# GpSimd's adds, scalings and casts moved behind two VectorE joints, and the rope's sum taken from PSUM by halves, in an eight-core vision tower

## The chip, the cores and the metric

The kernel runs on the 8 cores of one Trainium2 chip, one program on all of them, each with its own slice of the batch. The metric is the device time in microseconds (us) of the slowest core. Names of engines: PE is TensorE, DVE is VectorE, ACT is ScalarE, POOL is GpSimd, SP is SyncE, which here only issues DMAs.

## The reference

32 images of 224x224 become 1025 tokens of 64 channels (a class token and 1024 patches of 7x7). Two blocks follow, each `h = h + f(layernorm(h))` twice over. What matters here, cut down:

```python
h = h + gated_attention(layernorm(h))       # a gate: silu(g), group norm of one channel each
h = h + mixture_of_depths(layernorm(h))     # top 511 of 1025 tokens of an image through an MLP
h = h + rnn_over_images(layernorm(h))       # tanh recurrence whose step is the image
z = layernorm(h)                            # the last block's input
q, k = q * cos + rotate_half(q) * sin, k * cos + rotate_half(k) * sin      # rope
att = softmax(causal(q @ k.T / 4)); x = z + (att @ v) @ wo.T
out = x + sum_e weight_e * ((silu(f @ w1_e.T) * (f @ w3_e.T)) @ w2_e.T)    # f = rmsnorm(x), 2 of 8 experts
h = h + out
```

## The kernel before, in words

Channels lie on the partitions, two halves of an image's tokens on partitions 0 to 63 and 64 to 127, so that one image is a tile of 128 partitions by 2x257 (128x514). The recurrence runs over images, so each core carries all 32 images up to it and only its own 4 behind it. Each engine has its program written out by hand, and the engines meet at semaphores (`wait_ge`, `then_inc`).

**The front (`front_phase`, from L129).** Three times (n = 0, 1, 2) a layer norm is taken: squares, PE averages them for 16 images at once into a root tile, ACT takes ln and exp (`root`, L310), and `cut3` (L317) splits the root on DVE into three bf16 parts: a cast (L324), a scalar_tensor_tensor (L326), a cast (L328) and another scalar_tensor_tensor (L330), each counted in `split[n]`. Only then can PE spread a root over an image's partitions (`spread_it`, L345, its matmuls at L95 or L361) and DVE scale the image by it (`scale`, L377), reading the spread root from PSUM. For n = 1 the second 16 images are cut at L905 of DVE's program (`cut3(dve, 1, 1)`), between scalings of the first and of the second 16. Meanwhile PE follows a written order, `BETWEEN` (L118): router products (`w`, L561), spreads (`s`), the product of the roots with the router (`r`, L571); the three spreads after `r` are the first of the second 16 images.

Beside it POOL adds the normed images to the residual stream (L843 to L846): images 0 to 15 (`NXP`), one after another, each once its scaling and the router's four of its group are done. ACT and DVE use the sums in the perceptron stage that follows (`x_is_added`, L231), the rest of the images are added by DVE.

**The perceptron** starts with `widen` (L602) when DVE has scaled the last image; DVE runs the top-511 search beside it, from L925.

**The back (`back_phase`, L1056).** First block: PE projects q, k and v of an image by halves (`plain`, two PSUM pairs, L95 and L1465; `turned`, one PSUM pair, L1472), DVE multiplies the plain half by cos (L1551) and the turned half by sin (L1553), and adds the two whole products in SBUF (L1556). q and k are then split in three bf16 parts by ACT (L1501, L1506) and POOL (L1578, L1580); SP stores the parts to memory (`store`, L1396) and loads them back as stacks (`load`, L1402: 12 DMAs each), in the order store 0, load 0, store 1, store 2, load 1, store 3. Behind its last split POOL multiplies the four images by their last root (L1585, `x_normed`) and runs `prepare` (L1043): a cast of the experts' spreading matrix (L1046) and two scalings of the experts' weights (L1049). At the front of this block POOL has memsets and two casts of masks (L1442 to L1452).

Second block: attention. A first pass takes the maximum of each row of scores: PE products, DVE reductions from PSUM (L1781), and `join` (L1784) for each third of an image: small reductions (L1789 to L1793), a negated bf16 copy (L1797), its cast back (L1801) and the remainder (L1802). PE turns the result (L1611), ACT copies it (L1728), SP writes it into the q stack (`tops`, L1415), and the scores of that third can start (L1650). For the first image ACT waits ahead of its copies until all four stores have landed (L1719 to L1721). The four images run by a list that `steps` (L1167) builds; `r` in it is the division: DVE (L1828), then three POOL products (L1863, L1864, L1866). The maxima of the next image are taken ahead, among the scores of the present one.

Third block: the experts, for which PE waits until `prepare` has counted three (`E["scaled"]`).

Of the kernel before, what the change touches and what calls it, by code (L numbers as in the profile page):

```python
# [8 lines left out]
ALU = mybir.AluOpType  # L9
# [12 lines left out]
BO = B // NCORES  # L22
# [3 lines left out]
CH = 257  # L26
HP = 2 * CH
# [8 lines left out]
TC, NTC = 342, 3  # L36
# [81 lines left out]
BETWEEN = (("w", 2), ("s", 2), ("v", 1), ("w", 2), ("s", 4), ("w", 2), ("r", 1), ("s", 3), ("w", 1), ("s", 3), ("w", 1), ("s", 10))  # L118
NSEL = 4
NXP = 16  # L120
BITS = 31
PAIRS = BITS // 2
NSTEP = 1 + 1 + PAIRS + 2
# [5 lines left out]
def front_phase(nc, P, A, R, XO, HN, V4, whole, qkv, cst, sel_rows):  # L129
# [5 lines left out]
    with ExitStack() as c:  # L135
# [85 lines left out]
        def stream(r):  # L221
            return R[:, r, :, :] if own(r) else HC[:, r, :, :]
# [191 lines left out]
        with nc.Block() as block:  # L414
# [422 lines left out]
            @block.gpsimd  # L837
            def _(pool):

                for r in range(LATE[1]):  # L840
                    square_early(pool, r, 1)

                for i in range(NXP):  # L843
                    pool.wait_ge(normed[1], i + 1)
                    pool.wait_ge(w_fours, i // TILES_ + 1)
                    nc.gpsimd.tensor_tensor(stream(i), stream(i), XN[:, i, :, :], op=ALU.add).then_inc(x_added, 1)  # L846
                for r in range(BO):
                    pool.wait_ge(hid_swapped, 2 * r + 2)
                    pool.wait_ge(own_ready, 2 * r + 1)
                    nc.gpsimd.tensor_tensor(R[:, r, :, :], R[:, r, :, :], hid[r], op=ALU.add).then_inc(h_added, 1)  # L850
# [177 lines left out]
def expert_weights(nc, P, c, A):  # L1028


    ws = [P.sb(c, f"ex_w{n}", [128, NTL * 128]) for n in range(2)]
    w2 = P.sb(c, "ex_w2", [128, NTL, D])
    spread = P.sb(c, "ex_spread", [128, NTL * 128], BF16)
    ln2 = P.sb(c, "ln2", [128, 1])
    with ExitStack() as cc:
        plain = P.sb(cc, "ex_spread_plain", [128, NTL * 128])
    hu = [P.sb(c, f"ex_hu{n}", [128, 2, CH]) for n in range(6)]
    h4 = [P.sb(c, f"ex_out{n}", [128, 2, CH]) for n in range(2)]
    ex_in, scaled = P.sem("ex_in"), P.sem("ex_scaled")
    loads = [(ws[0][:], A["ex_w1"]), (ws[1][:], A["ex_w3"]), (ln2[:], A["ln2"]), (plain[:], A["spread"]),  # L1040
             (w2[:].rearrange("p t m -> p (t m)"), A["ex_w2"])]

    def prepare(pool):  # L1043

        pool.wait_ge(ex_in, 16 * len(loads))
        nc.gpsimd.tensor_copy(spread[:], plain[:]).then_inc(scaled, 1)  # L1046
        pool.wait_ge(scaled, 1)
        for m in range(2):
            nc.gpsimd.tensor_scalar(ws[m][:], ws[m][:], ln2[:, 0:1], None, ALU.mult).then_inc(scaled, 1)  # L1049
            pool.wait_ge(scaled, 2 + m)  # L1050

    return {"hu": hu, "h4": h4, "ws": ws, "w2": w2, "spread": spread, "ln2": ln2,
            "loads": loads, "in": ex_in, "scaled": scaled, "prepare": prepare}


def back_phase(nc, P, A, H3, XO, HN, V4, qkv, cst, E, parts_d, out_d, out_stored):  # L1056
# [3 lines left out]
    NQK = (NH + NKV) * HD  # L1060
    NR = HD * NT + 2
    TQ = TC // TB
    with ExitStack() as c:
# [65 lines left out]
        down, y_read = P.sem("ex_down"), P.sem("ex_y_read")  # L1129
        NXU = 2 * NTL  # L1130
        LAST_O, LAST_VAR, LAST_LOGITS = 2, 4, (5, 7)
        TURN_AT = {36 + 4 * k: RT + k for k in range(BO - RT)}


# [250 lines left out]
        with nc.Block() as block:  # L1385
# [71 lines left out]
            def _(pe):  # L1457

                for i in range(BO):
# [3 lines left out]
                    for h in range(2):  # L1463
                        n = 2 * i + h
                        if i >= 1:  # L1465
                            pe.wait_ge(cos_done, n - 1)
                            pe.wait_ge(v_copied, n - 1)
                        mm2(nc, plain[h], wq[:, h, 0, :], HN[:, i]).then_inc(plain_ready, 1)
                        if n >= 1:
# [16 lines left out]
            def _(act):  # L1486
# [8 lines left out]

                def first_part(i):

                    act.wait_ge(sum_done, i + 1)
                    if i >= 2:
                        act.wait_ge(stored[i % 2], PARTS_OUT * (i // 2))  # L1500
                    nc.scalar.activation(part[i % 2][:, 0, :], qc[i % 2][:], ACT.Copy).then_inc(p1_done, 1)  # L1501
# [33 lines left out]
            def _(dve):  # L1535
# [6 lines left out]
                for i in range(BO):  # L1542
                    k = i % 2
                    if i >= 2:
                        dve.wait_ge(p3_done, i - 1)
                    for h in range(2):
                        n, s = 2 * i + h, slice(HP * h, HP * h + HP)
                        qc_h, qs_h, cos_h, sin_h = (x[:, s].rearrange("p (c n) -> p c n", c=2) for x in (qc[k], qs[k], cos, sin))

                        dve.wait_ge(plain_ready, n + 1)  # L1550
                        nc.vector.tensor_tensor(qc_h, plain[h][0:NQK, :, 0:CH], cos_h, ALU.mult).then_inc(cos_done, 1)  # L1551
                        dve.wait_ge(turned_ready, n + 1)
                        nc.vector.tensor_tensor(qs_h, turned[0:NQK, :, 0:CH], sin_h, ALU.mult).then_inc(sin_done, 1)  # L1553
                    dve.wait_ge(cos_done, 2 * i + 2)
                    dve.wait_ge(sin_done, 2 * i + 2)
                    nc.vector.tensor_tensor(qc[k][:], qc[k][:], qs[k][:], ALU.add).then_inc(sum_done, 1)  # L1556
                    if i + 2 < BO:
                        normalise(i + 2)
                    if i == BO - 1:
# [13 lines left out]
            def _(pool):  # L1573
# [5 lines left out]
                    pool.wait_ge(p2_done, i + 1)  # L1579
                    nc.gpsimd.tensor_tensor(part[k][:, 2, :], qs[k][:], part[k][:, 1, :], op=ALU.subtract).then_inc(p3_done, 1)  # L1580

                pool.wait_ge(h_normed, BO - 1)
                for i in range(BO):
                    pool.wait_ge(rooted, BO + i)
                    nc.gpsimd.tensor_tensor(XO[:, i, :, :], XO[:, i, :, :], V4[:, i, :, :], op=ALU.mult).then_inc(x_normed, 1)  # L1585
                E["prepare"](pool)


            @block.tensor
            def _(pe):  # L1590
# [23 lines left out]

                def before():

                    pe.wait_ge(cos_done, 2 * BO)
                    pe.wait_ge(v_copied, 2 * BO)
                    pe.wait_ge(sin_done, 2 * BO)
                    pe.wait_ge(masks_cast, 2)  # L1620
# [224 lines left out]
            def _(pool):  # L1845
# [11 lines left out]
                def image(i):  # L1857
                    for kind, q in ORDER[i]:
                        if kind == "r" and not absent(i, kind, q):
# [4 lines left out]
                            nc.gpsimd.tensor_tensor(rec[x], rec[x], yv[x], op=ALU.mult).then_inc(newton, 1)  # L1864
                            pool.wait_ge(newton, 2 * (NTC * i + q) + 2)
                            nc.gpsimd.tensor_tensor(yn[x], rec[x], lden[x], op=ALU.mult).then_inc(y_normed, 1)  # L1866
                        elif kind == "residual":
                            residual(q)

# [336 lines left out]
```

## Time and profile before

| what | value |
|---|---|
| median of 3 runs | 771.17 us (765.59, 771.17, 772.15) |
| the profiled execution's own time | 775.54 us |
| its span on the slowest core (core 3) | 773.5 us |
| spans of the eight cores | 756.8 to 773.5 us |
| busy on core 3: PE, DVE, ACT, POOL | 87%, 70%, 52%, 18% |
| mean granted TensorE clock on core 3 | 0.929 of full speed |

The span runs from the first to the last instruction of a core; the device time of the same execution is 2.0 us above it. The times in rows count from the start of the span. In a timeline row stand the start, the time from the first start to the last end, the engine, the line, the operation, what it writes and reads, and how many were merged; in square brackets the idle time of the engine before it and who ended that. Rows merged with x4 or more overlap their neighbours a little.

### The profile page before, as it was taken

How to read it: one execution, taken by the hardware profiler on the slowest of the kernel's cores; microseconds unless marked ns; L12 is line 12 of the kernel's file. 1: busy time of each engine (PE TensorE's matmuls, PEld its weight loads, DVE VectorE, ACT ScalarE, POOL GpSimd, SP SyncE). 2: the span in 40 equal slices, each digit the busy share in tenths (PEclk: the TensorE clock that was granted, in tenths of full speed). 3: DMA queues.
4: the chain of work that ended last, by engine and by line, in shares of the span. 5: the costliest groups of instructions: out<-in, count | busy, mean ns of one | idle time of the engine just before them, and what ended most of it. 6: DMA issues, size and time to landing. Idle time of an engine off the chain costs nothing. (4 is left out here: it accounts for less than half of the span.)

```text
span 773.5 us, 20426 instructions; the slowest of 8 cores (756.8 to 773.5 us)
## 1 busy us (share of the span) xinstructions
PE 669.3 (87%) x8600; PEld 372.0 (48%) x8600; DVE 539.9 (70%) x1020; ACT 399.1 (52%) x683; POOL 136.4 (18%) x118
## 2 busy tenths in 40 slices
PE   3777898789999998998775998999899789899997
PEld 2323543347776554455552444454444355555553
DVE  1465777766689844556885887888723669988886
ACT  1444344328888787676443465554465453333332
POOL 0000454730000000004747111211132100000000
PEclk9977998979999999999975999999976799999999
DMA  5440000000025422000692040400000000000000
GB/s 157 160 147 1 1 3 1 2 1 3 3 64 160 158 58 69 1 3 5 194 142 50 12 54 1 63 2 2 1 1 1 2 2 3 15 3 16 3 16 15
DMA packets 17994, 30.79 MB, mean 40 GB/s; under 512 B 6144, under 2 KB 7968, under 8 KB 16992
## 3 DMA queue, kind: packets, MB, share of 16 engines
q1 hardware_dynamic: 17328, 28.44, 14.8%
q8 instruction: 68, 1.11, 0.6%
q10 hardware_dynamic: 576, 1.05, 0.4%
q14 instruction: 22, 0.18, 0.1%
HBM read 25.87 MB, written 3.55 MB: 38 GB/s over the span
## 5 line engine op out<-in xcount | busy, mean ns | idle before, releaser
L1781 DVE TENSOR_REDUCE mx<-pair 114x1 f32<-114x456 f32 (+3 forms) x188 | 108.1, 608 | 35.2 <-PE pair L1604 16.7
L1762 ACT ACTIVATE prob<-pair 128x684 f32<-128x684 f32 (+5 forms) x144 | 82.9, 597 | 66.7 <-PE pair L1653 44.1
L784 ACT ACTIVATE shared<-front_ps,b 128x514 f32<-128x514 f32 x128 | 82.8, 687 | 41.2 <-issue 20.7
L1971 ACT ACTIVATE V<-pair 128x514 f32<-128x514 f32 x88 | 52.8, 600 | 94.7 <-PE pair L1885 94.7
L1885 PE MATMUL pair<-HN,ex_w 64*64 64x257 f32 x1408 | 99.5, 396 | 1.7 <-DVE ex_hu L2002 1.2
L1601 PE MATMUL pair<-k_stack,q_stack 96*114 96x456 bf16 (+3 forms) x240 | 75.6, 352 | 10.9 <-DVE mx L1781 5.8
L602 PE MATMUL front_ps<-XN,w 64*64 64x257 f32 x1024 | 75.8, 393 | 2.5 <-DVE XN L377 1.3
L2002 DVE TENSOR_TENSOR ex_hu<-V,pair 128x514 f32<-128x514 f32 x88 | 60.6, 688 | 13.9 <-PE pair L1885 8.6
L1885 PEld LDWEIGHTS pair<-HN,ex_w 64*64 64x64 f32 x1408 | 47.2, 135 | 44.3 <-DVE ex_hu L2002 30.6
L1650 PE MATMUL pair<-q_stack,k_stack 98*128 98x342 bf16 (+8 forms) x288 | 61.9, 288 | 7.4 <-DMA q_stack<-nmT 3.1
L2014 DVE TENSOR_TENSOR ex_hu<-ex_hu,pair 128x514 f32<-128x514 f32 x88 | 60.8, 691 | 6.0 <-PE pair L1885 3.2
L620 PE MATMUL front_ps<-shared,w2c 64*64 64x257 f32 x896 | 61.5, 383 | 0.1
L1904 PE MATMUL pair<-ex_hu,ex_w 64*64 64x257 f32 x704 | 54.7, 380 | 5.6 <-DVE ex_out L1991 5.4
L377 DVE TENSOR_TENSOR XN<-HC,front_ps 128x514 f32<-128x514 f32 x64 | 42.7, 688 | 23.7 <-PE front_ps L95 12.4
L1601 PEld LDWEIGHTS pair<-k_stack,q_stack 96*114 96x114 bf16 x240 | 32.5, 141 | 47.4 <-DVE mx L1781 34.7
L602 PEld LDWEIGHTS front_ps<-XN,w 64*64 64x64 f32 x1024 | 42.1, 136 | 20.3 <-ACT shared L784 6.5
L1667 PE MATMUL pair<-prob,v 128*32 128x342 f32 (+8 forms) x576 | 49.6, 418 | 0.0
L266 POOL TENSOR_TENSOR XO<-HC 128x514 f32<-128x514 f32 x28 | 29.1, 1066 | 107.6 <-ACT HC L392 84.0
L620 PEld LDWEIGHTS front_ps<-shared,w2c 64*64 64x64 f32 x896 | 33.7, 132 | 17.3 <-ACT XN L799 7.4
L1650 PEld LDWEIGHTS pair<-q_stack,k_stack 98*128 98x128 bf16 (+1 forms) x288 | 27.5, 105 | 27.3 <-ACT prob L1762 9.3
L850 POOL TENSOR_TENSOR R<-R,XN 128x514 f32<-128x514 f32 x4 | 5.1, 1275 | 193.9 <-DVE XN L998 193.9
L1863 POOL TENSOR_TENSOR lden<-two,lden 128x342 f32<-128x342 f32 x12 | 10.9, 912 | 155.0 <-DVE lden L1828 155.0
(243 smaller groups left out, 1235.3 us busy)
## 6 DMA issues: line engine op xcount, KB each, us to landing
V<-sel_rows SPq DMA_DIRECT2D x64, 128.5 KB, 3.5
XN<-in_patches SPq DMA_DIRECT2D x16, 393.5 KB
q_stack<-parts_d SPq DMA_DIRECT2D x24, 128.5 KB, 4.7
parts_d<-part SPq DMA_DIRECT2D x12, 192.8 KB, 7.8
k_stack<-parts_d SPq DMA_DIRECT2D x24, 64.2 KB, 4.9
ex_w<-in_ex_w SPq DMA_DIRECT2D x2, 704.0 KB, 6.6
out<-ex_out ACTq DMA_DIRECT2D x4, 257.0 KB, 2.7
XN<-in_pick SPq DMA_DIRECT2D x1, 1024.0 KB, 8.2
```

The costliest lines, as they stand in the source:

```text
L602: last = nc.tensor.matmul(S[n % 2][rows(z), h, 0:CH], w1[rows(h), 128 * m + 64 * z:128 * m + 64 * z + 64], XN[rows(h), i, q, :], start=Tru ...
L620: last = nc.tensor.matmul(S[2][rows(h), q, 0:CH], (w2 if own(x) else w2c)[rows(z), m, :], gelu_out[rows(z), x % 2, m, q, h, :], start=turn ...
L784: nc.scalar.activation(gelu_out[:, i % 2, m, q, :, :], S[(4 * i + k) % 2][:, :, 0:CH], ACT.Gelu_apprx_tanh, bias=b1[:, m:m + 1]).then_inc( ...
L1601: last = nc.tensor.matmul(to, Q[g][0:HD * NT, h, TB * t:TB * t + TB], K[g][0:HD * NT, h // 2, s:s + w], start=True, stop=not edge)
L1650: last = nc.tensor.matmul(slot[0:m, z, 0:w], K[i % 3][:, kv, SB * s:SB * s + m], Q[i % 3][:, 2 * kv + z, t0:t0 + w], start=True, stop=not ...
L1762: nc.scalar.activation(prob[(u // 2) % 3][0:m, 2 * kv:2 * kv + 2, 0:w], ps[n % 2][0:m, :, 0:w], ACT.Exp, scale=0.25).then_inc(expd, 1)
L1781: nc.vector.tensor_reduce(out, places[(NU * x + n) % len(places)][0:TB, 0:nh * w].rearrange("p (h n) -> p h n", h=nh), axis=AX.X, op=ALU.m ...
L1885: last = nc.tensor.matmul(out[64 * c:64 * c + 64, h, 0:CH], w[64 * h:64 * h + k, 128 * t + 64 * c:128 * t + 64 * c + 64], x[64 * h:64 * h ...
L1904: last = nc.tensor.matmul(yp[64 * h:64 * h + 64, q, 0:CH], w2[64 * z:64 * z + 64, t, :], hu[2 * (tile % 3) + q][64 * z:64 * z + 64, h, :], ...
L1971: nc.scalar.activation(sl[n % 2][:], gp[:, :, 0:CH], ACT.Silu).then_inc(silu_done, 1)
L2002: nc.vector.tensor_tensor(buf[:], sl[n % 2][:], up[:, :, 0:CH], ALU.mult).then_inc(gated, 1)
L2014: nc.vector.tensor_tensor(buf[:], buf[:], wp[:, :, 0:CH], ALU.mult).then_inc(weighted, 1)
```

## The change

Three things, all on who works when, with the same result.

In the front, POOL's add of image 5 waits until the second root is split (`split[1]` at 8).

In the first back block, the cos product is written over the plain half in PSUM instead of into `qc`; the sum is taken by halves, from PSUM and the sin product, the first half between cos and sin of the second. PE's next plain product and ACT's first part wait for the sums instead of the cos products.

POOL's last-root product of the four images waits until ACT has copied the turned maxima of two thirds (`nm_copied` at 2), and `prepare` is given out piece by piece behind POOL's division steps number 2, 3 and 4.

```diff
+REST_AT = 5
...
                     pool.wait_ge(w_fours, i // TILES_ + 1)
+                    if i == REST_AT:
+                        pool.wait_ge(split[1], 8)
                     nc.gpsimd.tensor_tensor(stream(i), stream(i), XN[:, i, :, :], op=ALU.add).then_inc(x_added, 1)
...
-    def prepare(pool):
-
-        pool.wait_ge(ex_in, 16 * len(loads))
-        nc.gpsimd.tensor_copy(spread[:], plain[:]).then_inc(scaled, 1)
-        pool.wait_ge(scaled, 1)
-        for m in range(2):
+    def prepare(pool, m):
+
+        if m == 2:
+            pool.wait_ge(ex_in, 16 * len(loads))
+            nc.gpsimd.tensor_copy(spread[:], plain[:]).then_inc(scaled, 1)
+        else:
             nc.gpsimd.tensor_scalar(ws[m][:], ws[m][:], ln2[:, 0:1], None, ALU.mult).then_inc(scaled, 1)
-            pool.wait_ge(scaled, 2 + m)
...
+        PREPARE_AT = {2: 2, 3: 0, 4: 1}
...
                         if i >= 1:
-                            pe.wait_ge(cos_done, n - 1)
+                            pe.wait_ge(sum_done, n - 1)
...
-                    act.wait_ge(sum_done, i + 1)
+                    act.wait_ge(sum_done, 2 * i + 2)
...
+                    def add_turned(h):
+
+                        dve.wait_ge(cos_done, 2 * i + h + 1)
+                        dve.wait_ge(sin_done, 2 * i + h + 1)
+                        nc.vector.tensor_tensor(qc_h[h], qs_h[h], plain[h][0:NQK, :, 0:CH], ALU.add).then_inc(sum_done, 1)
+
                     for h in range(2):
...
+                        n, in_bank = 2 * i + h, plain[h][0:NQK, :, 0:CH]
                         dve.wait_ge(plain_ready, n + 1)
-                        nc.vector.tensor_tensor(qc_h, plain[h][0:NQK, :, 0:CH], cos_h, ALU.mult).then_inc(cos_done, 1)
+                        nc.vector.tensor_tensor(in_bank, in_bank, cos_h[h], ALU.mult).then_inc(cos_done, 1)
+                        if h == 1:
+                            add_turned(0)
                         dve.wait_ge(turned_ready, n + 1)
-                        nc.vector.tensor_tensor(qs_h, turned[0:NQK, :, 0:CH], sin_h, ALU.mult).then_inc(sin_done, 1)
-                    dve.wait_ge(cos_done, 2 * i + 2)
-                    dve.wait_ge(sin_done, 2 * i + 2)
-                    nc.vector.tensor_tensor(qc[k][:], qc[k][:], qs[k][:], ALU.add).then_inc(sum_done, 1)
+                        nc.vector.tensor_tensor(qs_h[h], turned[0:NQK, :, 0:CH], sin_h[h], ALU.mult).then_inc(sin_done, 1)
+                    add_turned(1)
...
-                pool.wait_ge(h_normed, BO - 1)
+                pool.wait_ge(nm_copied, 2)
                 for i in range(BO):
                     pool.wait_ge(rooted, BO + i)
                     nc.gpsimd.tensor_tensor(XO[:, i, :, :], XO[:, i, :, :], V4[:, i, :, :], op=ALU.mult).then_inc(x_normed, 1)
-                E["prepare"](pool)
...
-                    pe.wait_ge(cos_done, 2 * BO)
+                    pe.wait_ge(sum_done, 2 * BO)
...
                             nc.gpsimd.tensor_tensor(yn[x], rec[x], lden[x], op=ALU.mult).then_inc(y_normed, 1)
+                            if NTC * i + q in PREPARE_AT:
+                                E["prepare"](pool, PREPARE_AT[NTC * i + q])
```

## Rows read from the trace of the kernel before

**Rows 1.** Page, busy us (share of span) and instructions of each engine.
```profile
PE 669.3 (87%) x8600; PEld 372.0 (48%) x8600; DVE 539.9 (70%) x1020; ACT 399.1 (52%) x683; POOL 136.4 (18%) x118
```

**Rows 2.** Timeline of core 3 around the second split.
```profile
146.10 16.10 POOL L846 TENSOR_TENSOR HC<-HC,XN 128x514 f32<-128x514 f32 x12
...
147.97 0.93 DVE L324 CAST rstd_part<-rstd 128x514 bf16<-128x514 f32 x1
...
149.13 2.00 PE L571 MATMUL front_ps<-rstd,own_row 128*128 128x257 f32 x8
...
152.02 1.64 DVE L330 SCALAR_TENSOR_TENSOR rstd_thirds<-rstd_part,less,rstd_rest 128x514 bf16<-128x514 bf16 x1
...
153.72 0.62 PE L95 MATMUL front_ps<-rstd_thirds,pick 128*128 128x257 bf16 x4 [2.58 <-DVE rstd_thirds L330]
154.15 2.08 DVE L377 TENSOR_TENSOR XN<-HC,front_ps 128x514 f32<-128x514 f32 x3 [0.49 <-PE front_ps L95]
...
166.19 5.07 PE L602 MATMUL front_ps<-XN,w 64*64 64x257 f32 x40 [1.32 <-DVE XN L377]
```

**Rows 3.** Timeline of core 3, DVE: the first split, with POOL idle.
```profile
49.05 0.43 DVE L324 CAST rstd_part<-rstd 128x514 bf16<-128x514 f32 x1 [1.33 <-ACT rstd L315]
...
50.77 0.76 DVE L330 SCALAR_TENSOR_TENSOR rstd_thirds<-rstd_part,less,rstd_rest 128x514 bf16<-128x514 bf16 x1
```

**Rows 4.** Timeline of core 3, PE: two router groups of equal size.
```profile
155.43 1.94 PE L561 MATMUL front_ps<-HC,wr 128*32 128x257 f32 x16
...
158.60 1.08 PE L561 MATMUL front_ps<-HC,wr 128*32 128x257 f32 x16
```

**Rows 5.** Busy by stretch: length, PE, PEld, DVE, ACT, POOL, clock, DMA share, GB/s.
```profile
156.00:158.00 2.00, 2.00 (x20) 0.76 (x13) 0.27 (x2) 0.00 (x0) 2.00 (x3) 0.50 0.00 0
```

**Rows 6.** Instructions of line L1556: ns min/median/max, first and last start.
```profile
L1556 DVE TENSOR_TENSOR qc<-qc,qs x4: 1226/1414/2330, 369.9 to 390.6; 96x1028 f32<-96x1028 f32 x4
```

**Rows 7.** Timeline of core 3: first split of q and k, and the fourth's.
```profile
374.15 2.13 POOL L1578 TENSOR_TENSOR qs<-qc,part 96x1028 f32<-96x1028 f32 x1 [0.26 <-POOL mask L1452]
...
399.15 1.06 ACT L1501 ACTIVATE part<-qc 96x1028 bf16<-96x1028 f32 x1 [8.24 <-DMA parts_d<-part]
```

**Rows 8.** Timeline of core 3 around the first image's second join.
```profile
409.20 2.77 DVE L1797 TENSOR_SCALAR nmh<-mx 114x12 bf16<-114x12 f32 x1
...
410.58 1.36 POOL L1046 CAST ex_spread<-ex_spread_plain 128x1408 bf16<-128x1408 f32 x1
412.04 7.78 POOL L1049 TENSOR_SCALAR ex_w<-ex_w,ln 128x1408 f32<-128x1408 f32 x2
413.16 0.78 ACT L1728 ACTIVATE nmT<-pair 8x342 bf16<-8x342 f32 x2 [4.92 <-PE pair L1611]
...
416.12 0.44 PE L1650 MATMUL pair<-q_stack,k_stack 98*128 98x342 bf16 x1 [3.09 <-DMA q_stack<-nmT]
```

**Rows 9.** DMAs of the parts, core 3, 405 to 412: issues, and time to landing.
```profile
L1400 SPq DMA_DIRECT2D parts_d<-part x3: 417/422/422, 405.5 to 406.4; - x3
...
DMA to landing us min/median/max: 5.9/6.5/6.8
```

**Rows 10.** Timeline of core 6: the first image's first copy and first scores.
```profile
408.93 0.44 ACT L1728 ACTIVATE nmT<-pair 8x342 bf16<-8x342 f32 x1 [4.88 <-DMA parts_d<-part]
...
413.37 0.45 PE L1650 MATMUL pair<-q_stack,k_stack 98*128 98x342 bf16 x1 [0.58 <-issue]
```

**Rows 11.** Timeline of core 3 at division step 2.
```profile
475.60 0.92 POOL L1866 TENSOR_TENSOR yn<-rec,lden 128x342 f32<-128x342 f32 x1
475.86 0.68 DVE L1797 TENSOR_SCALAR nmh<-mx 114x12 bf16<-114x12 f32 x1
...
477.60 0.31 PE L1601 MATMUL pair<-k_stack,q_stack 96*114 96x228 bf16 x1 [0.70 <-DVE mx L1781]
```

**Rows 12.** Timeline of core 3 at division step 3.
```profile
485.35 0.72 DVE L1802 SCALAR_TENSOR_TENSOR nm<-mx,nmh 114x12 f32<-114x12 f32 x1
486.13 0.91 POOL L1866 TENSOR_TENSOR yn<-rec,lden 128x342 f32<-128x342 f32 x1
```

More of the change, by code:

```diff
@@ L1545, in _ @@
                         dve.wait_ge(p3_done, i - 1)
+                    qc_h, qs_h, cos_h, sin_h = ([x[:, HP * h:HP * h + HP].rearrange("p (c n) -> p c n", c=2) for h in range(2)]
+                                                for x in (qc[k], qs[k], cos, sin))
+                    def add_turned(h):
+                        dve.wait_ge(cos_done, 2 * i + h + 1)
+                        dve.wait_ge(sin_done, 2 * i + h + 1)
+                        nc.vector.tensor_tensor(qc_h[h], qs_h[h], plain[h][0:NQK, :, 0:CH], ALU.add).then_inc(sum_done, 1)
                     for h in range(2):
-                        n, s = 2 * i + h, slice(HP * h, HP * h + HP)
-                        qc_h, qs_h, cos_h, sin_h = (x[:, s].rearrange("p (c n) -> p c n", c=2) for x in (qc[k], qs[k], cos, sin))
+                        n, in_bank = 2 * i + h, plain[h][0:NQK, :, 0:CH]
                         dve.wait_ge(plain_ready, n + 1)
-                        nc.vector.tensor_tensor(qc_h, plain[h][0:NQK, :, 0:CH], cos_h, ALU.mult).then_inc(cos_done, 1)
+                        nc.vector.tensor_tensor(in_bank, in_bank, cos_h[h], ALU.mult).then_inc(cos_done, 1)
+                        if h == 1:
+                            add_turned(0)
                         dve.wait_ge(turned_ready, n + 1)
-                        nc.vector.tensor_tensor(qs_h, turned[0:NQK, :, 0:CH], sin_h, ALU.mult).then_inc(sin_done, 1)
-                    dve.wait_ge(cos_done, 2 * i + 2)
-                    dve.wait_ge(sin_done, 2 * i + 2)
-                    nc.vector.tensor_tensor(qc[k][:], qc[k][:], qs[k][:], ALU.add).then_inc(sum_done, 1)
+                        nc.vector.tensor_tensor(qs_h[h], turned[0:NQK, :, 0:CH], sin_h[h], ALU.mult).then_inc(sin_done, 1)
+                    add_turned(1)
                     if i + 2 < BO:
```

## The prediction

> **What bounds the kernel now.** I read the busy line of the page first: PE is busy 87% of the span, POOL 18% [rows 1]. So a change on POOL and DVE pays only where PE stands idle behind one of them, and the chain of waits and the timeline are read for such places. There are two sorts in the diff's reach.
>
> The first is the second split of the root. On core 3 the four DVE instructions run from 147.97 to 152.02 + 1.64 = 153.66, which is 5.69 us, while POOL's adds run in one unbroken stretch from 146.10 to 162.20; PE ends its router root at 149.13 + 2.00 = 151.13 and then idles 2.58 until the split is through [rows 2]. The first split, with POOL idle, takes 50.77 + 0.76 - 49.05 = 2.48 [rows 3]. The reader is to see that the same four instructions cost 3.2 us more beside POOL.
>
> The second is `join`. Its small negation L1797 lasts 2.77 on core 3, through POOL's stretch of multiplications and up to within 0.1 us of the next POOL start (412.04) [rows 8]; at division step 2 it takes 0.68 and ends as POOL's product ends (476.54 against 476.52) [rows 11]; at step 3 L1802 has 0.72 and again POOL's product follows at once [rows 12]. So these small DVE instructions get through only between two of POOL's.
>
> **The front, priced.** With POOL's sixth add waiting for the split, POOL has at most 5 adds to do before it; each takes 16.10 / 12 = 1.34 (rows of a merged stretch), and these five are started as their images come and are through by about the cut's start. The cut then takes 2.48 and ends at 150.45. PE does not start there: its router root ends at 151.13. So of the 3.2 us that DVE saves, PE gets 153.72 - 151.13 = 2.6, the rest has nothing to move: **-2.6**.
>
> The gap has a second price. After it, in 156 to 158, the granted clock is 0.50, that is the 1.2 GHz level [rows 5], and the router group there takes 1.94, where its equal later takes 1.08 [rows 4]. Before the clock fell PE had stood idle 2.58 us. Without that gap I take the group at the higher level: **-0.9** (1.94 - 1.08 = 0.86). Bounds: 0, if the fall has another cause, and -1.7, if the smaller groups of that stretch gain as much again.
>
> What is queued behind POOL's new wait: 11 adds. From 150.5 at 1.34 each they end at about 165.2, instead of 162.2. The first who need those sums are ACT and DVE in the perceptron, which starts at 166.19 [rows 2], about 3.5 earlier after the change, at 162.7; its order takes the images from the first on, which are long added. DVE scales meanwhile from PSUM at 2.08 / 3 = 0.69 each beside POOL's adds today, so they are not slowed [rows 2]. What is new is that POOL's last two adds lie under the first instructions of the top-511 search on DVE, which comes with the perceptron. One of these can be held up by one add: 0 to +1.34; I take 0, since PE has the perceptron's matmuls to run meanwhile. If that cover were gone it would cost 1.3.
>
> **The rope, priced.** Four whole sums (1.23 to 2.33, median 1.41 [rows 6]) become eight halves, of which one per image stands behind the last product: half of the median is 0.7, so 0.6 to 1.2 would be saved per image by DVE, and more where a POOL instruction stretched the sum. A product written into PSUM does not stand in the trace; the nearest row is L377, which reads PSUM and SBUF at 0.69 for a larger tile [rows 2]; if it cost twice that, the two products of an image would take back 1.4. The path here is not DVE: for the first image POOL's split at 374.15 is released by POOL's own mask cast, not by ACT's part, and for the fourth ACT's first part waits 8.24 for the landing of a store [rows 7]. An earlier sum therefore waits in front of the same POOL casts and DMAs. PE's new wait (on the sums, not the cos products) holds its next plain product back by about a half sum, 0.7, behind which stand v and the turned product; the same slack covers it. I take **0**, with bounds -1.7 (one sum's worth of a long 2.33 less a half sum, if the stores start as much earlier) and +1.4.
>
> **The last-root product and the matrix cast, moved out of the first join.** The 2.77 us of L1797 shrink to a few tenths. But on core 3 the next link, ACT's first copy, waits for the landing of the fourth store: issued until 406.4, landing 6.7 later or so, 413.1 [rows 9], and the copy starts at 413.16 [rows 8]. So core 3 gains **0**. From the copy to PE's first scores there are 416.12 - 413.16 = 2.96. On core 6 the copy starts at 408.93, held by a landing, and the scores only at 413.37 [rows 10]: 413.37 - 408.93 - 2.96 = 1.48 are the join's and go. Over the eight cores, worked out so, the gain is 0, 0, 0.58, 0.83, 0.92, 1.12, 1.30 and 1.48, a mean of 0.78. Bounds: 0 to -2.6 (nearly the whole of L1797). The four products themselves start a few us later and are wanted only when the residual of an image is added, tens of us on: 0. No DMA is issued by what moves; SP's queue is not passed.
>
> **The three pieces behind division steps 2, 3, 4.** They are the cast of 1.36 and two scalings of 7.78 / 2 = 3.89 [rows 8]. Step 2: POOL's yn ends at 476.52, and DVE's L1797 has been waiting since 475.86 for just that [rows 11]. If POOL goes straight into the cast, as it does today between its products, L1797 is let in only at 476.52 + 1.36 = 477.88, that is 1.34 later than its 476.54. Behind it stand the casts of the join and three reductions of scores, and PE already waits 0.70 for these, so it lands on PE: **+1.3** (bounds 0, if DVE slips in first, and +1.4). Step 3: L1802 ends at 486.07, before POOL's yn starts at 486.13 and ends at 487.04 [rows 12], so the join is over 0.97 before the scaling begins; the scaling meets reductions from PSUM, which POOL's stretches do not hold. Step 4 the same: 0 for both. The experts need `scaled` more than 100 us later.
>
> The Trainium skill ("SBUF — State Buffer", section "SBUF: two separate sides") says that the ports shared by GpSimd and VectorE are an exclusive lock, which whichever instruction starts first holds to its end. Rows 2 and 8 agree that the small ones wait for whole POOL instructions. By that rule alone a VectorE instruction already waiting might take the lock as yn ends; L1797 would then go at once and L1802 behind it would pay most of the cast instead, as an estimate 1.1 rather than 1.3, and the sum would be 0.2 us lower.
>
> **The sum.** Core 3's profiled execution: -2.6 - 0.9 + 0 + 0 + 1.3 = -2.2, from 775.5 (span 773.5) to 773.3. The median of the runs, 771.17, is 4.4 below that execution, so its slowest core need not be as core 3 was here; I take the mean of the cores' join gain there: -2.2 - 0.8 = -3.0, which is 768.2.
>
> **Rivals.**
> *The join counts in full and the cast hides.* If the stores land earlier, as the sums come earlier, the join's 2.6 go everywhere, and L1797 slips in ahead of the cast: -2.6 - 0.9 - 2.6 = -6.1, 765.1. For it: core 6's copy was early by 4 us [rows 10]. Against: core 3's landing [rows 9], and a cast as late as POOL's queue has it. 0.18.
> *The half clock stays or comes back elsewhere.* PE closes the gap but the group in 155 to 158 stays at 1.94, and the join's gain is there: -2.6 - 0.8 + 1.3 = -2.1; with another group losing 0.9 elsewhere -1.2, 770.0. For it: the clock's fall is seen at one place only, with one gap ahead of it [rows 5]. 0.14.
> *The other side: the weights' scalings meet the joins of steps 3 and 4.* Each is 3.89 long. It decides when the join falls 0.97 us or more later relative to POOL's yn than in rows 12; then an instruction of the join waits a whole scaling, PE's reductions behind it, and twice 3.9 is added: -3.0 + 7.8 = +4.8, 776.0. For it: steps 2 and 3 differ by about a us in just this. Against: two of two must miss. 0.06.
> *It does not do what it says.* The time is given back: PE comes 3.5 earlier to the perceptron, and the top-511 search, held by POOL's late adds, or the selection behind it, ends as late as now: -3.5 + 1.3 (a late add) + 1.3 (the cast) + 0.9 (a group at half clock elsewhere) = 0, 771.2. 0.10.
> The forecast itself has 0.52.
>
> **How the numbers follow.** The forecast's own bounds are 768.2 - 0.8 (clock) - 1.7 (rope) = 765.7 and 768.2 + 1.4 + 0.9 = 770.5. The first rival with the further bounds reaches 762.5, and the give-back with an unlucky rope 772.6; the runs of before lie 6.6 apart, which is why I round outward to 762.0 and 773.0. Outside are the slower rival and the tails. A difference under 1% (7.7 us) is about what a measurement of this kernel cannot tell from none. Faster than 763.5: the first rival's lower part and little of the forecast, 0.13. Slower than 778.9: the slower rival's upper part, 0.05. Within: 0.82.
>
> **What would show it.** In the profile after: the split near 148 takes about 2.5, the first spread behind it stands right behind L571 with no idle time named for DVE, and the clock in the stretch behind is 1.00, with 1.1 for its router group. POOL's adds end near 165. L1797 in the first image takes under 0.5, and ACT's first copy is still released by a landing. At division step 2 L1797 or L1802 is stretched to 1 to 2 us beside L1046, and PE's wait behind it grows from 0.70 to about 2. The prediction is wrong if the clock stays at half there, if the copy on core 3 moves with the join, or if a join beside a scaling lasts 3.9.

## The result and the profile after

The changed kernel takes 766.96 us as a median of 20 runs, the kernel before 772.26 over as many beside it: a ratio of 0.9935, interval 0.991 to 0.9959, so 3.2 to 7.0 us less. The forecast stood at 3.0 less and 768.2. The ratios and the means below leave out runs in which one die was slowed at a lower clock, or that stood over 1.5% above the fastest of their kernel. The spans of the eight cores, as a mean over cores and runs, scatter less than the slowest core does and serve below as a second measure: 757.7 for the changed kernel, and 762.6, 762.7 and 763.0 for the one before in the three sets of experiments, each of which has its own runs of it.

PE works off the same 8600 matmuls in the same order in both kernels, so the start of each can be set against its start before. The table gives how much shorter or longer PE's way between two such matmuls became, as a mean over the eight cores (us). Half clock is here and below a granted clock of 0.50, the 1.2 GHz level.

| stretch of PE's order | changed kernel | forecast |
|---|---|---|
| router root to first spread behind the split | -2.76 | -2.6 |
| from there into the perceptron | -2.17 | -0.9 |
| third norm (near 305) | -1.38 | 0 |
| first block of the back and first join | -1.32 | -0.8 |
| division step 2 | +1.20 | +1.3 |
| everything else behind the front | +0.2 | 0 |
| sum | -6.2 | -3.0 |

The sum is that of one profiled execution of each kernel; the times above, from many runs, make it about 5.

The two busy lines hardly differ [rows 1]; DVE has four instructions more, the halved sums, and PE does the same work in less time. The page of the changed kernel (its slowest core, 7), busy us and instructions of each engine:

```profile
PE 661.5 (87%) x8600; PEld 368.8 (48%) x8600; DVE 533.6 (70%) x1024; ACT 399.2 (52%) x683; POOL 134.3 (18%) x118
```

The timeline of core 3 of the changed kernel around the second split (lines of the code are one or a few further down than before):

```profile
145.46 1.29 POOL L849 TENSOR_TENSOR HC<-HC,XN 128x514 f32<-128x514 f32 x1
...
147.34 0.42 DVE L325 CAST rstd_part<-rstd 128x514 bf16<-128x514 f32 x1
...
148.50 2.00 PE L572 MATMUL front_ps<-rstd,own_row 128*128 128x257 f32 x8
...
149.05 0.75 DVE L331 SCALAR_TENSOR_TENSOR rstd_thirds<-rstd_part,less,rstd_rest 128x514 bf16<-128x514 bf16 x1
149.98 13.79 POOL L849 TENSOR_TENSOR HC<-HC,XN 128x514 f32<-128x514 f32 x11 [3.23 <-DVE rstd_thirds L331]
...
150.34 0.61 PE L95 MATMUL front_ps<-rstd_thirds,pick 128*128 128x257 bf16 x4
...
151.87 1.08 PE L562 MATMUL front_ps<-HC,wr 128*32 128x257 f32 x16
...
161.26 3.68 PE L603 MATMUL front_ps<-XN,w 64*64 64x257 f32 x32 [1.32 <-DVE XN L378]
```

The split runs from 147.34 to 149.80, 2.46 us as the undisturbed one [rows 3], and PE's first spread follows the router root with no idle time. Its router group has 1.08 where it had 1.94 [rows 4]. From the router root's start the perceptron begins 161.26 - 148.50 = 12.76 later; before it was 166.19 - 149.13 = 17.06 [rows 2]. The clock says why the second number fell by more than the gap. Core 3 of the changed kernel by stretches (length, busy PE, PEld, DVE, ACT, POOL, granted clock, DMA share, GB/s), against 0.50 in [rows 5]:

```profile
150.00:154.00 4.00, 3.40 (x39) 1.80 (x41) 2.59 (x5) 0.00 (x0) 4.00 (x4) 1.00 0.00 0
154.00:158.00 4.00, 3.06 (x30) 1.10 (x22) 4.00 (x8) 0.00 (x0) 4.00 (x4) 1.00 0.00 0
...
161.00:164.50 3.50, 3.24 (x28) 1.46 (x32) 2.00 (x6) 1.43 (x3) 2.77 (x3) 0.51 0.01 2
...
300.00:304.00 4.00, 3.17 (x25) 1.06 (x16) 1.60 (x3) 2.77 (x5) 0.00 (x0) 1.00 0.59 178
```

The same places in the kernel before, core 3:

```profile
165.20:172.00 6.80, 5.81 (x54) 2.90 (x58) 3.13 (x11) 3.43 (x5) 0.00 (x0) 0.50 0.02 4
305.20:308.60 3.40, 3.40 (x18) 1.30 (x18) 1.46 (x3) 0.99 (x2) 0.00 (x0) 0.50 0.88 228
```

The full clock now holds up to the perceptron; that stage's start alone is at half, for half as long as before (3.4 against 6.8 us on core 3). The last line of each lies in the third norm: there all eight cores of the kernel before show a half-clock stretch, of the changed kernel one.

In the back, the rope's DVE instructions of the changed kernel by group (core 3; count | busy us, mean ns of one | idle before):

```profile
L1561 DVE TENSOR_TENSOR pair<-pair,shared 96x514 f32<-96x514 f32 x8 | 5.5, 686 | 1.8 <-PE pair L95 1.8
L1565 DVE TENSOR_TENSOR qs<-pair,shared 96x514 f32<-96x514 f32 x8 | 5.5, 683 | 1.9 <-PE pair L1475 1.9
L1556 DVE TENSOR_TENSOR qc<-qs,pair 96x514 f32<-96x514 f32 x8 | 5.4, 679 | 0.4
```

A product written into PSUM (686 ns) costs what one written into SBUF does (683), and the half sums take 679 each where a whole one took 1414 [rows 6]. What ended POOL's and ACT's idle time in that block, and the first join (timeline of core 3, changed kernel):

```profile
366.14 2.13 POOL L1588 TENSOR_TENSOR qs<-qc,part 96x1028 f32<-96x1028 f32 x1 [0.25 <-POOL mask L1455]
...
389.48 1.06 ACT L1504 ACTIVATE part<-qc 96x1028 bf16<-96x1028 f32 x1 [5.03 <-DMA parts_d<-part]
...
402.82 0.17 DVE L1806 TENSOR_SCALAR nmh<-mx 114x12 bf16<-114x12 f32 x1
...
403.57 0.91 ACT L1737 ACTIVATE nmT<-pair 8x342 bf16<-8x342 f32 x2 [5.00 <-DMA parts_d<-part]
404.56 4.96 POOL L1595 TENSOR_TENSOR XO<-XO,V 128x514 f32<-128x514 f32 x4 [8.52 <-ACT nmT L1737]
...
406.53 0.44 PE L1659 MATMUL pair<-q_stack,k_stack 98*128 98x342 bf16 x1 [2.53 <-DMA q_stack<-nmT]
```

The releasers of the splits are those of [rows 7]: POOL's own mask cast for the first, the landing of a store for the fourth part. The first copy waits for a landing on all eight cores, as it did on seven before, core 6 among them [rows 10]; for core 3 the row before names PE's product L1611 instead [rows 8], which ended at 413.03, about when the last store landed (issued by 406.4, 5.9 to 6.8 to landing [rows 9]). The negation is down from 2.77 to 0.17, and from copy to scores core 3 still takes 406.53 - 403.57 = 2.96. Division step 2 and the scaling at step 3:

```profile
465.49 0.93 POOL L1875 TENSOR_TENSOR yn<-rec,lden 128x342 f32<-128x342 f32 x1
...
465.77 0.68 DVE L1806 TENSOR_SCALAR nmh<-mx 114x12 bf16<-114x12 f32 x1
...
466.35 1.38 POOL L1050 CAST ex_spread<-ex_spread_plain 128x1408 bf16<-128x1408 f32 x1
466.48 0.17 DVE L1810 CAST nm<-nmh 114x12 f32<-114x12 bf16 x1
466.57 1.18 DVE L1811 SCALAR_TENSOR_TENSOR nm<-mx,nmh 114x12 f32<-114x12 f32 x1
...
468.52 0.31 PE L1610 MATMUL pair<-k_stack,q_stack 96*114 96x228 bf16 x1 [1.71 <-DVE mx L1790]
...
476.27 0.72 DVE L1811 SCALAR_TENSOR_TENSOR nm<-mx,nmh 114x12 f32<-114x12 f32 x1
...
478.03 3.84 POOL L1052 TENSOR_SCALAR ex_w<-ex_w,ln 128x1408 f32<-128x1408 f32 x1
```

The negation L1806 has 0.68 as before and ends as yn does (466.45, 466.42). It is the remainder, L1811, that ends as the cast does (467.75, 467.73), and PE waits 1.71 instead of 0.70 [rows 11]. The cast L1810 between them is not held. At step 3 the remainder ends at 476.99, a microsecond ahead of the scaling.

### The profile page after: what moved, and what is told of

Its sections match the earlier page's. It is cut to its first block and busy times, and to the rows that moved or that the text cites. A ratio compares the mean times of both kernels' runs of the same rounds, so it can differ in the third digit from the quotient of the medians.

```text
span 761.7 us, 20433 instructions; the slowest of 8 cores (750.2 to 761.7 us)
## 1 busy us (share of the span) xinstructions
PE 661.5 (87%) x8600; PEld 368.8 (48%) x8600; DVE 533.6 (70%) x1024; ACT 399.2 (52%) x683; POOL 134.3 (18%) x118
## 5 line engine op out<-in xcount | busy, mean ns | idle before, releaser
L1676 PE MATMUL pair<-prob,v 128*32 128x342 f32 (+8 forms) x576 | 48.0, 406 | 0.0
L968 DVE TENSOR_TENSOR XN<-XN,V 128x514 f32<-128x514 f32 x32 | 22.1, 691 | 22.5 <-ACT XN L800 20.6
```

Source lines behind the costliest of these rows:

```text
L1676: last = nc.tensor.matmul(av[x][32 * h:32 * h + 32, t0 - TC * q:TC], v[0:m, s, 32 * h:32 * h + 32], prob[p % 3][0:m, h, 0:w], start=(s == ...
```

## The experiments

**One part at a time.** Three kernels made from the one before, and the changed kernel with its cast elsewhere, all beside the same runs of the kernel before.

The front alone:

```diff
+REST_AT = 5
...
+                    if i == REST_AT:
+                        pool.wait_ge(split[1], 8)
```

> The kernel before with the front's wait alone (POOL's sixth add waits for the second split). Theory: the front carries nearly all of the change's 5 us. PE's first spread behind the split comes 2.7 us earlier on every core, the half clock that stood from the split to the perceptron shrinks, so that the perceptron starts 4 to 5 us earlier, and the third norm's half-clock stretch near 305 goes as it did in the changed kernel (another 1.4): 4.5 to 6 us in all, a ratio of 0.992 to 0.994. Rival A (the clock's other places are chance): 2.7 to 3.5 us, 0.9955 to 0.9965. Rival B (the gain is made in the back block): under 1 us.

765.38 us, ratio 0.9938 (0.9907 to 0.9969), mean over the cores 757.6 against 762.6. The gap gives -2.76 on every core, the stretch into the perceptron -2.05, the third norm -0.81 (three cores of eight still have a half-clock stretch there). By the time the front alone makes as much as the changed kernel; the interval, 2.4 us to either side, leaves room for a us or two from the rest. Rival B falls; A's 0.9955 to 0.9965 lies within the interval, though above the ratio found, and the step at the perceptron speaks against it.

This kernel has the old first join, and on core 6 it shows what POOL's moves take away:

```profile
386.67 7.61 DVE L1800 TENSOR_SCALAR nmh<-mx 114x12 bf16<-114x12 f32 x1
...
388.00 4.95 POOL L1588 TENSOR_TENSOR XO<-XO,V 128x514 f32<-128x514 f32 x4
...
392.89 1.36 POOL L1049 CAST ex_spread<-ex_spread_plain 128x1408 bf16<-128x1408 f32 x1
...
394.62 0.73 PE L1614 MATMUL pair<-ident,nm 114*8 114x114 f32 x3 [10.06 <-DVE nm L1805]
```

The negation waited 7.61 us through a split, the four products and the cast, and ended at 394.28, as the cast did (394.25). So it was passed over at each start of a product and of the cast. On core 0 the remainder was held so, for 8.21.

The rope alone, the four hunks on `plain`, `sum_done` and `add_turned`:

```diff
-                    act.wait_ge(sum_done, i + 1)
+                    act.wait_ge(sum_done, 2 * i + 2)
...
-                        nc.vector.tensor_tensor(qc_h, plain[h][0:NQK, :, 0:CH], cos_h, ALU.mult).then_inc(cos_done, 1)
+                        nc.vector.tensor_tensor(in_bank, in_bank, cos_h[h], ALU.mult).then_inc(cos_done, 1)
```

> The kernel before with the rope's halves alone. Theory: 0, within 1 us: POOL's first split still starts 14.7 us behind the block's last norm product and the fourth part still waits for a store to land, though the fourth image's sum ends some 0.5 to 5 us earlier. Rival: the earlier fourth sum brings the last store and the first copy of the turned maxima forward: 1 to 1.7 us faster. A ratio of 0.999 to 1.001 against 0.998.

770.67 us, ratio 1.0 (0.9973 to 1.0028), mean over the cores 762.2 against 762.6. No gain that can be told from none; the interval does not exclude the rival's 0.998. ACT's first copy starts 51.8 us behind a fixed matmul just ahead of the block, as a mean over the cores, against 53.0 before, 51.6 in the front alone, where the rope is the old one, and 52.9 in the changed kernel, where it is the new one: landings scatter by as much as the rope could bring.

POOL's moves alone (`nm_copied` and `PREPARE_AT`):

```diff
-                pool.wait_ge(h_normed, BO - 1)
+                pool.wait_ge(nm_copied, 2)
...
-                E["prepare"](pool)
...
+                            if NTC * i + q in PREPARE_AT:
+                                E["prepare"](pool, PREPARE_AT[NTC * i + q])
```

> The kernel before with POOL's moves alone (last-root products behind the copies, cast and scalings behind division steps 2, 3, 4). Theory: two terms of opposite sign. From ACT's first copy to PE's later scores 1.1 us less as a mean over the cores (the negation of the first join at 0.17 instead of up to 3.4), and 1.0 us more at division step 2, where the remainder of the join lasts 1.18 instead of 0.16 under the cast: 0 +- 0.5 us, a ratio of 0.9995 to 1.0005. Rival: the moves are worth 1 us or more either way, by half-clock stretches that fall elsewhere.

772.19 us, ratio 1.0021 (0.9997 to 1.0046), mean over the cores 762.7. From first copy to a later fixed score product PE takes 14.9 us instead of 15.6, so the join's term is there; but step 2 costs 1.82 instead of 1.0, since on five of eight cores the clock falls to half behind PE's longer wait. No term was wrong in kind, one was short; the interval does not exclude the rival's loss of 1 us or more.

The cast at division step 5 in the changed kernel:

```diff
-        PREPARE_AT = {2: 2, 3: 0, 4: 1}
+        PREPARE_AT = {3: 0, 4: 1, 5: 2}
```

> The changed kernel with the cast behind division step 5 instead of step 2. Theory (the cast holds the join's remainder): at step 2 the remainder is back at 0.16, PE's products come 1.0 us earlier there on every core, and at step 5, where the join is over before POOL's last product, nothing is lost: 1.0 us faster than the changed kernel, 6 us faster than before, a ratio near 0.992. Rival (the wait is given back at the next join, where PE waits for DVE anyway): no gain over the changed kernel, 0.9935.

763.28 us, ratio 0.9899 (0.9864 to 0.9934), mean over the cores 754.2, 3.5 below the changed kernel where 1.0 was expected (a second set, below, gives 0.5). Step 2 on core 3:

```profile
464.07 0.16 DVE L1811 SCALAR_TENSOR_TENSOR nm<-mx,nmh 114x12 f32<-114x12 f32 x1
...
465.01 0.31 PE L1610 MATMUL pair<-k_stack,q_stack 96*114 96x228 bf16 x1 [0.71 <-DVE mx L1790]
```

The remainder is back at 0.16, PE's wait at 0.71, and step 2 stands at 0.00 against the kernel before on all eight cores, with no half clock near it. The cast's place at step 2 was the whole of its price there.

**The gap and the clock.** Two kernels take the gap and the slow split apart. In the first the split stays slow, and PE has its last two router groups in the gap:

```diff
-... ("r", 1), ("s", 3), ("w", 1), ("s", 3), ("w", 1), ("s", 10))
+... ("r", 1), ("w", 2), ("s", 16))
```

> The kernel before, with the last two router groups of PE (2 x 1.08 us) put into the gap in front of the late split; the split stays late and slow. Theory (the clock falls because PE stood idle there): PE idles 0.4 instead of 2.6, no half clock in the stretch behind; from the router root to the perceptron DVE alone decides, 16 scalings at 0.61 behind the split, so that the perceptron starts about 15 us behind the router root instead of 17.05 (12.76 in the changed kernel), and the half clock at its start shrinks too: 2 to 4 us faster than before, a ratio of 0.995 to 0.9975. Rival (the clock falls for the slow pace of the scalings behind the gap, where PE has 0.38 of work in 0.60): the half clock stays, 1 to 1.5 us faster, 0.998 to 0.9985.

768.12 us, ratio 0.9929 (0.9896 to 0.9961), mean over the cores 758.5 against 762.7. PE on core 3 by timeline, and the clock by stretches (columns as above):

```profile
137.90 2.00 PE L571 MATMUL front_ps<-rstd,own_row 128*128 128x257 f32 x8
139.83 1.95 PE L561 MATMUL front_ps<-HC,wr 128*32 128x257 f32 x32
142.50 0.62 PE L95 MATMUL front_ps<-rstd_thirds,pick 128*128 128x257 bf16 x4 [0.72 <-DVE rstd_thirds L330]
...
152.69 1.10 PE L602 MATMUL front_ps<-XN,w 64*64 64x257 f32 x16 [1.33 <-DVE XN L377]
```

```profile
145.00:149.00 4.00, 2.67 (x14) 0.85 (x14) 4.00 (x8) 0.00 (x0) 4.00 (x4) 1.00 0.00 0
149.00:154.00 5.00, 2.63 (x24) 1.03 (x24) 4.89 (x11) 0.53 (x1) 1.98 (x2) 1.00 0.02 3
```

With the gap filled the clock stays full behind the split, though the scalings set the same slow pace. On all eight cores it falls only within 2.8 us of the perceptron's start (on five ahead of it, in the last scalings). The perceptron starts 152.69 - 137.90 = 14.79 behind the router root, 2.3 earlier than before, as expected. The ratio is better than the 0.995 to 0.9975 expected; PE's starts show 3.4 us as a mean over the cores (2.2 up to the perceptron, 0.4 at its start, 0.7 in the third norm), within the 2 to 4.

In the second the split is quick, as in the change, and PE is made to idle behind it:

```diff
                             router_root()
+                            pe.wait_ge(x_added, 7)
```

> The changed kernel with one more wait: PE's first spread behind the split waits for POOL's seventh add, so that PE idles some 2 us where the gap was, though the split is as quick as in the changed kernel. Theory (PE's idle time costs itself and the clock behind it): the perceptron starts 2.0 later for the gap and about 1.5 more for a half-clock stretch behind it, 16.2 us behind the router root instead of 12.76; half clock at the perceptron's start lasts 6.8 again instead of 3.4: 3.5 to 5 us slower than the changed kernel, a ratio of 0.998 to 1.0 against before. Rival (the clock behind does not care): 2.0 us slower, 0.996.

768.41 us, ratio 0.9929 (0.9896 to 0.9961), mean over the cores 760.9, 3.2 above the changed kernel. PE on core 3, and the stretch behind its wait:

```profile
145.38 2.00 PE L572 MATMUL front_ps<-rstd,own_row 128*128 128x257 f32 x8
149.41 0.62 PE L95 MATMUL front_ps<-rstd_thirds,pick 128*128 128x257 bf16 x4 [2.02 <-POOL HC L850]
...
150.94 1.51 PE L562 MATMUL front_ps<-HC,wr 128*32 128x257 f32 x16
...
161.87 3.67 PE L604 MATMUL front_ps<-XN,w 64*64 64x257 f32 x32 [1.32 <-DVE XN L378]
```

```profile
151.40:154.80 3.40, 3.40 (x30) 1.45 (x26) 2.10 (x4) 0.00 (x0) 3.40 (x4) 0.51 0.00 0
```

The half clock is back on all eight cores, in the same place. The perceptron starts 161.87 - 145.38 = 16.49 behind the router root: 3.73 later than in the changed kernel, of which 2.19 is the later first spread and 1.54 the stretch behind it. So it is PE's idle time that brings the slow stretch, not the slow split, and by the trace the theory holds. The ratio does not bear it out: it lies below the 0.998 to 1.0 expected and below the rival's 0.996, and by it this kernel cannot be told from the changed one; the half clock at the perceptron's start was longer again on three cores only, not on all, as I had expected.

**The cast's lock, sized.** A scaling of 3.84 in the cast's place:

```diff
-        PREPARE_AT = {2: 2, 3: 0, 4: 1}
+        PREPARE_AT = {2: 0, 3: 1, 5: 2}
```

> The changed kernel with a weights' scaling of 3.84 us in the cast's place behind division step 2, the other at step 3, the cast at step 5. Theory (what holds the join's remainder is the whole POOL instruction that began ahead of it): the negation still ends with POOL's product, the remainder lasts 3.6 instead of 1.18, PE's products at step 2 come 3.5 us later than before instead of 1.0, and on several cores a half-clock stretch follows: 2.5 to 4 us slower than the changed kernel. Rival of the prediction (POOL runs straight into its next instruction and the negation waits): the negation lasts 4.5, the remainder 0.16. Rival (DVE gets turns within a long POOL instruction): the remainder stays near 1.2.

767.02 us, ratio 0.9933 (0.9888 to 0.9977), mean over the cores 758.9. Step 2 on core 3:

```profile
462.75 0.93 POOL L1875 TENSOR_TENSOR yn<-rec,lden 128x342 f32<-128x342 f32 x1
...
463.02 0.68 DVE L1806 TENSOR_SCALAR nmh<-mx 114x12 bf16<-114x12 f32 x1
463.72 3.86 POOL L1052 TENSOR_SCALAR ex_w<-ex_w,ln 128x1408 f32<-128x1408 f32 x1
463.82 3.12 DVE L1811 SCALAR_TENSOR_TENSOR nm<-mx,nmh 114x12 f32<-114x12 f32 x1
...
467.72 0.44 PE L1610 MATMUL pair<-k_stack,q_stack 96*114 96x228 bf16 x1 [3.66 <-DVE mx L1790]
```

The negation keeps its 0.68; the remainder grows with the POOL instruction, to 3.12 where 3.6 was expected, and PE waits 3.66. It ends at 466.94, 0.64 ahead of the scaling's end in its row (on all seven cores that show it, by as much), so it was held for most of the scaling, not shown to be held to its end. Seven cores lose 4.3 to 5.3 at step 2, the last part of it by half clock; on the eighth the remainder took its 0.16 from 0.08 us behind the scaling's start, and nothing was lost. My prediction's version (the negation waits) is out at this place. By the ratio this kernel cannot be told from the changed one; the mean over the cores is 1.2 above it, 3.1 above a second set of its runs (755.8, below), where 2.5 to 4 were expected.

**Two further places.** The changed kernel, cast at step 5, with the last two router groups among the spreads:

```diff
-... ("r", 1), ("s", 3), ("w", 1), ("s", 3), ("w", 1), ("s", 10))
+... ("r", 1), ("s", 5), ("w", 1), ("s", 5), ("w", 1), ("s", 6))
```

> The changed kernel with the cast at division step 5 and the last two router groups set among the spreads behind the split (five spreads, group, five, group, six, in place of three, group, three, group, ten). Theory: DVE's scalings, which pace that stretch, no longer wait 0.65 for a spread, and PE has work in its slow tail: the perceptron starts 0.5 to 0.7 earlier, and the half clock of 3.4 us at its start may go (1.7 at most): 0.5 to 2.4 us faster than the changed kernel with the cast at step 5, a ratio against before of 0.987 to 0.990. Rival: a group takes 1.08 of PE while three spreads are in hand, DVE runs dry behind it, nothing is won: 0.990.

764.29 us, ratio 0.9889 (0.9849 to 0.993), mean over the cores 754.7, that is no different from the cast at step 5. PE on core 3:

```profile
139.71 2.00 PE L572 MATMUL front_ps<-rstd,own_row 128*128 128x257 f32 x8
...
152.11 4.36 PE L603 MATMUL front_ps<-XN,w 64*64 64x257 f32 x40 [1.32 <-DVE XN L378]
```

The perceptron starts 12.40 behind the router root instead of 12.76: 0.36 won, less than the 0.5 expected, and the half clock at its start stays on every core.

The three pieces together behind the four products, beside the changed kernel and the cast at step 5 once more:

```diff
-        PREPARE_AT = {2: 2, 3: 0, 4: 1}
+        PREPARE_AT = {}
...
                     nc.gpsimd.tensor_tensor(XO[:, i, :, :], XO[:, i, :, :], V4[:, i, :, :], op=ALU.mult).then_inc(x_normed, 1)
+                for m in (2, 0, 1):
+                    E["prepare"](pool, m)
```

> The changed kernel with cast and both scalings together right behind the four last-root products (no pieces at the division steps). They run for 9.1 us in a stretch of some 20 us between two joins. Theory: no join meets them, step 2 is as in the kernel before (remainder 0.16, no half clock near 470), so this is as good as the cast at step 5: mean over the cores 754 to 755, ratio 0.989 to 0.991. Rival (the memset of the weights' parts, now 9 us later, or the reductions of that stretch suffer): at best like the changed kernel, 757 to 758, 0.9935.

> The changed kernel beside the two others on one chip. Theory: 0.9935 again, mean over the cores 757 to 758, 3 us above the two kernels without the cast at step 2: 1.0 for the held remainder and the rest for half-clock stretches near 470, on some cores only. Rival (the difference of 3.5 was chance between calls): within 1.2 us of them.

> The changed kernel with the cast at division step 5, again. Theory: 754 to 755 as a mean over the cores, ratio 0.990. Rival: 756.5 to 758, as the changed kernel, with a ratio of 0.993.

Together 764.83 us, 0.9917 (0.989 to 0.9945), mean over the cores 756.3. Changed kernel 765.02, 0.9927 (0.99 to 0.9955), 755.8. Cast at step 5 764.2, 0.9888 (0.985 to 0.9926), 755.3. Step 2 costs 0.00 on every core in the first and third and 2.18 as a mean in the changed kernel, whose clock falls there on seven cores of eight. Core 3 of it, by stretches:

```profile
463.00:466.70 3.70, 1.98 (x17) 0.72 (x15) 3.48 (x6) 0.80 (x2) 1.69 (x2) 1.00 0.00 0
466.70:470.00 3.30, 2.81 (x11) 1.35 (x11) 0.52 (x1) 1.79 (x4) 0.00 (x0) 0.50 0.00 0
```

So the price of the cast at step 2 is sure in the trace, and the cast at step 5 has the lower ratio both times, but in this set the means over the cores, 755.3 to 756.3, lie within 1.0 us of each other, and the changed kernel's is not the highest. That is what the rival said (within 1.2), and not the 3 us that I expected: the price is not shown in the time. Of the versions tried it and the one with the groups spread are the best against the kernel before; that either beats the changed kernel is not secured.

## Why the prediction was right, and where it was not

- *The split and the gap.* As predicted: POOL's adds held the four DVE instructions; 5.69 became 2.46, of which PE gets 2.76, since the router root ends later than the split. The adds end at 163.77, and the first search instructions of DVE run beside them with no loss on the path.
- *The clock behind the gap.* The mechanism was right and is shown both ways (gap filled: full clock; gap put back: half). The size was not: I priced one router group at 0.9, and with the spreads between the groups and the scalings behind them it is 1.5 up to the perceptron. Another 0.65 (0.4 to 0.7 in the kernels with the quick split and no gap) lies beyond, in the shorter half clock at the perceptron's start, which I had not counted at all.
- *The third norm.* Missing from the sum. With the quick split and no gap, 12 half-clock cores of 64 remain there (eight kernels), with the old split and its gap 24 of 24 (three kernels); the difference is worth 0.7 to 1.8 as a mean over the cores. The two kernels that take gap and split apart lie between, 6 of 8 with the gap filled and 5 of 8 with it put back. So the stretch hangs on the front, but neither the gap nor the slow split alone decides it, and how it reaches a place 140 us later stays open.
- *The rope at 0.* It held as far as the runs can tell, for the reasons given: POOL's masks for the first image, a landing for the fourth. The doubt about writing PSUM fell, 686 against 683 ns.
- *The first join.* 0 on core 3 but for 0.5 that came behind the first scores; over the cores the way from copy to a later score product fell from 15.6 to 14.5, 1.15 against the forecast 0.78. That the copy waits for a landing was right. What the join costs is no fixed sum, though: it hangs on when the stores land, and with the front alone the same way took 18.2, longest on cores 0 and 6, where an instruction of the join was held for 8.21 and 7.61; on core 0 the copy itself waited for the join there.
- *The cast at step 2.* The price, 1.3 against 1.20, was right only in sum. The step that failed is "L1797 is let in only at 477.88": DVE's waiting negation gets in as POOL's yn ends, and the remainder behind it pays, 1.18 instead of 0.16, on all 32 cores with the cast there. That is the course that the exclusive lock of the Trainium skill ("SBUF — State Buffer", section "SBUF: two separate sides") gave in the prediction, with 1.1 estimated and 1.0 measured. Beside it stands a term that I had not seen: behind PE's wait of 1.71 the clock falls on one to seven cores of eight. In the first join a negation did wait on as I had assumed [rows 8]; the rows of the kernel before do not tell which of the two courses a join takes.
- *The scalings at 0.* Right, by the 1.04 us between remainder and scaling at step 3. The slower rival's price is borne out where a scaling does meet the join: 4.2 as a mean.

The forecast, 3.0 less, lies just short of what was measured, 3.2 to 7.0. The term that was too small is the clock: behind the gap it is worth 1.5 + 0.65 + 1.4 = 3.5 us in the trace, in three places, where I gave it 0.9 in one. The first rival's 6.1 less comes as near to the measured time, but by luck: the cast did not hide, and core 3's copy did not move with the join.

## What to carry to other kernels

Where a slow engine's instruction lies under a short chain of another, price the chain from a place where the slow one is idle, and then look where the waiting engine could have begun at the earliest: only that part is gained. Count an idle gap of TensorE twice, once itself and once for the half-clock stretch behind it, and try first whether other work of TensorE fits into the gap; here that alone gave 3.4 of the front's 6.3 us by PE's starts. A long GpSimd instruction is put where no join can meet it, not right behind the GpSimd product that a join is already waiting for: a wait of a microsecond more on TensorE was followed by half clock on 18 of 32 cores.

## What the runs showed of the hardware that I had not expected

- A TensorE wait of 1.7 us at division step 2 was followed by half clock on 18 of 32 cores (four kernels with the cast there: 1, 5, 5 and 7 of eight); with 0.7 at the same place on none of 64 (eight kernels). The same program had one core in one execution and seven in another.
- At division step 2 a waiting DVE instruction gets its turn as a POOL product ends, and the next DVE instruction is held by the POOL instruction behind it (1.18 under a cast of 1.38 on 32 of 32 cores, 3.12 under a scaling of 3.86 on 7 of 8). The small cast from bf16 between them ran in 0.17 under the same POOL instruction, and so did the reductions from PSUM at their usual time.
- This is not so at every boundary between two POOL instructions. In the first join the negation was passed over where a product or the cast followed a product, for 2.77 us on core 3 of the kernel before [rows 8] and for 7.61 on core 6 with the front alone, and got in where the cast or a scaling ended. In the old `prepare` POOL waits for its own count behind the cast and each scaling, which might let DVE in; behind yn it has no such wait, so that alone does not decide, and the cause stays open.
